# A gather semaphore per head parity and a chunked first top-k search in a whole-model kernel

### What does this kernel compute?

```python
# block 1
q = (layernorm(x) @ Wq).reshape(B, N, 16, 16).transpose(0, 2, 1, 3)
k, v = context @ Wk, context @ Wv              # 4096 rows, the same split into heads
attn = softmax(einsum('bhid,bhjd->bhij', q, k) * 16 ** -0.5)
x = x + (attn @ v) @ Wo
...
# block 4
Q = (x_text @ Wq).reshape(Bb, Tt, 4, 32)
K = (x_vision @ Wk).reshape(Bb, 4096, 4, 32)
scores = einsum('bthd,bghd->bhtg', Q, K) / sqrt(32)
topv, topi = top_k(scores, 32)
probs = softmax(topv)                          # put back at topi, zero elsewhere
attn_mean = attn.mean(axis=1)
c_t = einsum('btg,bgd->btd', attn_mean, x_vision @ Wv)
...
```

### Which lines change?

The transfers of the gathers count on one of two semaphores, by parity of the head, where they counted on one. The copy of sums of head h waits until the gather of head h - 2, which read the same half of `ostage`, has landed; before, it waited for the gather of head h - 1. The final additions wait on both semaphores. In block 4, the search of the first piece waits chunk by chunk, for the copies of 512 scores, where it waited for all eight; the other seven pieces wait as before.

```diff
-                    sp.dma_start(opart[f, h // 8, g, 0, :], st[0:HD, :]).then_inc(S("o_in"), 16)
+                    sp.dma_start(opart[f, h // 8, g, 0, :], st[0:HD, :]).then_inc(S(f"o_in{h % 2}"), 16)
                     sp.dma_start(opart[f, h // 8, g, 1, :], st[HD:HD + 1, :].unsqueeze(1).broadcast_to([1, HD, T]))\
-                        .then_inc(S("o_in"), 16)
+                        .then_inc(S(f"o_in{h % 2}"), 16)
...
-            for name, n in (("uv_ready", 1), ("primed", 1), ("sin_ready", 2), ("K_staged", 1), ("K_out", 16), ("o_in", 128)):
+            for name, n in (("uv_ready", 1), ("primed", 1), ("sin_ready", 2), ("K_staged", 1), ("K_out", 16), ("o_in0", 128), ("o_in1", 128)):
                 nc.vector.sem_inc(S(name), n)
...
                     if i == SLOTS + LATE - 1:
-                        keep_head(p * 2, 0)
-
-            def keep_head(h, k):
+                        keep_head(p, 0)
+
+            def keep_head(pair_of, k):
+
+                h = pair_of * 2 + k
 
                 dve.wait_ge(S("pv_done"), h * SLOTS + (SLOTS + BUFS))
-                dve.wait_ge(S("o_in"), h * 128 + 128)
+                dve.wait_ge(S(f"o_in{k}"), pair_of * 128 + 128)
                 nc.vector.tensor_copy(ostage[0:O_ROWS, k, :], bank(6 + k)[0:O_ROWS, 0:T]).then_inc(S("o_staged"), 1)
...
             def finish(m):
 
-                dve.wait_ge(S("o_in"), 128 * (8 * m + 8) + 128)
+                for k in range(2):
+                    dve.wait_ge(S(f"o_in{k}"), 128 * (4 * m + 4) + 128)
...
             def find(n):
 
                 a, k8 = Asc[:, n % 3, :], m8[:, n % 2, :]
-                dve.wait_ge(S("A_copied"), CH * (n + 1))
                 for c in range(M // PART):
+                    if n == 0 and c % (512 // PART) == 0:
+                        dve.wait_ge(S("A_copied"), c * PART // 512 + 1)
+                    elif c == 0:
+                        dve.wait_ge(S("A_copied"), CH * (n + 1))
                     last = nc.vector.max(cand[:, 8 * c:8 * c + 8], a[:, PART * c:PART * (c + 1)])
```

More of the change, by code:

```diff
@@ L1489, in _ @@
                 slots(p + 1, 0, LATE)
-                keep_head(p * 2 + 1, 1)
+                keep_head(p, 1)
             slots(PAIRS - 1, LATE, 2 * SLOTS, True)
             def finish(m):
-                dve.wait_ge(S("o_in"), 128 * (8 * m + 8) + 128)
+                for k in range(2):
+                    dve.wait_ge(S(f"o_in{k}"), 128 * (4 * m + 4) + 128)
                 link(tt(opart[:, m, 0:2], opart[:, m, 0:2], opart[:, m, 2:4], ALU.add))
@@ L1501, in _ @@
             finish(0)
-            keep_head(H - 1, 1)
+            keep_head(PAIRS - 1, 1)
             finish(1)
```

### Where does the old version spend its time?

The page is one execution under the profiler, slowest core; times in us unless marked ns, Lnnn a source line. Parts: engine busy times, 40 slices in busy tenths (PEclk is TensorE's granted clock), DMA queues, the critical chain, the costliest instruction groups (busy, mean ns, idle before and its releaser), DMA issues.

```text
span 957.8 us, 12047 instructions
## 1 busy us (share of the span) xinstructions
PE 624.1 (65%) x3989; PEld 425.8 (44%) x3994; DVE 662.6 (69%) x1417; ACT 443.8 (46%) x746; POOL 244.1 (25%) x183
## 2 busy tenths in 40 slices
PE   5866500169999998994572238565466086748998
PEld 2355400136666665562331124222144073638997
DVE  3889956967877776763488343999996945236776
ACT  2358636615665655564031024445637230235664
POOL 3046635610000000000335200003430200007996
PEclk9878755558999999998685557877779589768999
DMA  8000393050546555333800400000000009500000
GB/s 211 2 23 3 45 123 46 4 68 7 67 60 77 69 61 69 87 99 113 257 0 0 132 0 1 0 1 0 1 1 0 0 33 427 220 0 1 2 1 12
DMA packets 33867, 55.68 MB, mean 58 GB/s; under 512 B 13417, under 2 KB 28521, under 8 KB 31601
## 3 DMA queue, kind: packets, MB, share of 16 engines
q1 hardware_dynamic: 33744, 54.91, 26.8%
q10 hardware_dynamic: 64, 0.03, 0.0%
HBM read 38.90 MB, written 1.31 MB: 42 GB/s over the span
## 4 chain that ended last, share of the span: by engine, by line
DVE 27%; PE 12%; ACT 4%; issue 4%; POOL 3%; DVEq 0%; ACTq 0%; POOLq 0%
DVE y L1642 6%; DVE EB L1684 3%; POOL prod L1254 3%; PE PS L798 2%; DVE m L1646 2%; DVE h_part L1790 2%; DVE euc L1806 2%; DVE zT L1648 2%; ACT h_part L1021 1%; DVE hw L1807 1%; PE PS L809 1%; DVE euc L1805 1%; PE PS L688 1%; PE PS L855 1%; PE PS L895 1%
## 5 line engine op out<-in xcount | busy, mean ns | idle before, releaser
L1012 ACT ACTIVATE prob<-PS 128x512 f32<-128x512 f32 x256 | 139.0, 595 | 90.5 <-PE PS L593 90.1
L1436 DVE TENSOR_REDUCE mxp<-PS 128x1 f32<-128x1024 f32 x128 | 150.7, 1219 | 27.5 <-PE PS L585 26.6
L593 PE MATMUL PS<-qst,kst 128*128 128x256 f32 x512 | 93.7, 305 | 2.6 <-ACT prob L1012 2.6
L593 PEld LDWEIGHTS PS<-qst,kst 128*128 128x128 f32 x512 | 77.2, 193 | 37.5 <-ACT prob L1012 29.6
L585 PE MATMUL PS<-kst,qst 128*128 128x512 f32 x256 | 81.4, 442 | 1.5 <-DVE mxp L1436 1.5
L574 PE MATMUL PS<-UV 128*16 128x16 f32 x512 | 16.3, 186 | 96.2 <-POOL UV L1225 60.1
L1642 DVE MAX8 y<-Asc 128x8 f32<-128x64 f32 x512 | 65.6, 208 | 15.5 <-ACT Asc L1077 15.3
L1271 POOL TENSOR_TENSOR AM<-AM,EB 128x4096 f32<-128x4096 f32 x4 | 35.5, 8864 | 150.5 <-ACT EB L1102 150.5
L610 PE MATMUL PS<-prob,vst 128*17 128x256 f32 x1024 | 69.3, 389 | 0.9 <-ACT prob L1012 0.9
L1241 POOL MEMSET wraw<- 64x512 f32 x1 | 0.5, 519 | 259.1 <-DVE zT L1499 259.1
L895 PE MATMUL PS<-z_part,gu_part 128*128 128x256 f32 x432 | 61.9, 295 | 5.7 <-POOL gu_part L1281 5.6
(11 more groups left out here) (340 smaller groups left out, 1329.6 us busy)
## 6 DMA issues: line engine op xcount, KB each, us to landing
kst<-k_hi SPq DMA_DIRECT2D x32, 256.0 KB, 6.5
gup<-in_gupT_dram SPq DMA_DIRECT2D x4, 2048.0 KB, 24.0
kst<-k_lo SPq DMA_DIRECT2D x16, 256.0 KB, 8.7
down<-in_downT_dram SPq DMA_DIRECT2D x4, 1024.0 KB, 25.9
ctxn<-in_ctx_dram SPq DMA_DIRECT2D x1, 3072.0 KB, 10.9
ctxT<-in_ctxT_dram SPq DMA_DIRECT2D x4, 512.0 KB, 5.7
opart<-ostage SPq DMA_DIRECT2D x128, 16.0 KB, 2.1
ctxT<-in_ctxT_dram SPq DMA_DIRECT2D x1, 2048.0 KB, 13.5
```

Source lines behind the costliest of these rows:

```text
L593: last = nc.tensor.matmul(bank(4 + j % 2)[:, u * T:(u + 1) * T], kst[:, h // 2 % STACKS, (2 * j + u) * P:(2 * j + u + 1) * P], qst[:, h % ...
L1012: nc.scalar.activation(prob[:, i % BUFS, :], bank(4 + i % 2), ACT.Exp, scale=HD ** -0.5)\
L1436: nc.vector.reduce_max(mxp[:, n, s:s + 1], PS[:, 2 * (s % 2):2 * (s % 2) + 2, :].rearrange("p a b -> p (a b)"), AX).then_inc(S("s_free"), 1)
```

### How long did it take before?

| quantity | value |
|---|---|
| time, median of 3 executions (lowest to highest) | 957.47 us (953.81 to 958.39) |
| profiled execution: time, span of the trace | 959.58 us, 957.8 us |
| busy share of the span: TensorE, VectorE, ScalarE, GpSimd | 65%, 69%, 46%, 25% |
| loop of block 1, from the first to the last copy of sums | 234.45 to 444.89 us |
| copy of sums (L1474) idle until a gather landed | 15.0 us in 9 times, longest 2.7 us |
| one gather transfer, issue to landing, median | 2.1 us |
| the 64 MAX8 of a piece at L1642, in each of the pieces 0 to 3 | 8.20 to 8.21 us |

### What happened to the run time?

Change in run time: -1.6%.

The changed kernel takes 942.46 us (median, 940.12 to 943.66) where the kernel before takes 957.93 us beside it: ratio 0.9841, 95% interval 0.9802 to 0.9879, so by the ratio 15.2 us less (11.6 to 19.0), 1.6%. The profiled execution took 942.67 us, its span is 940.9 us; before, these were 959.58 and 957.8.

A forecast was written before the change was run, and what follows sets the result against it. Ten heads of the first attention at the free pace, 131.5 us instead of 146.87, bounded that gain at 15.4 us; 10 were expected. With 7.2 us from the search, 957.5 - 10 - 7.2 = 940 us, between 932 and 948.

The forecast's parts named there:

- The sum: Whole kernel: 957.5 us less 10 us in the first attention and 7.2 us in the second gives 940 us.
- 10 us from the heads of block 1: First attention: some 9 us earlier at the scores of head 14, about 1 us more behind that point.
- The chance of 0.95 given to "faster": Whole kernel: chances given were faster 0.95, same 0.04, slower 0.01.
- The step that failed: First attention, head 14: TensorE waits for queries where it waited for maxima, so scores begin only some 9 us earlier.
- the pace of the queue: First attention: the queue sending gathers and query loads issues without a gap, is itself slow, and isn't touched by the change.
- The case named against the forecast: Key and query loads hold every head at the old pace, TensorE's clock falls: about 957 us; chance of same 0.04.
- The term of the search: Second attention, first piece's search: all but the last chunk hides behind the copies, 7.2 us of 8.21 us.
- It reached the end: Second attention: VectorE is nearly always busy through the eight pieces, so the search's 7.2 us should reach the end.

### Why the prediction of 940 us was right, and which step of it was not

**The sum held.** Forecast were 10 us from the heads of block 1 and 7.2 us from the search of block 4, 940 us in all. Measured were 942.46 us, 15.2 us less than before. The chance of 0.95 given to "faster" fits a gain clear of zero, as measured (1.2 to 2.0%); 2% is reached neither by the forecast itself (1.8%) nor by the measured median. The two traces differ by 16.9 us: 11.2 at the first search (its copies start at 572.40 us instead of 583.56), 17.05 at the second (591.71 instead of 608.76), and no more than that at the end. Of the 11.2 about 1.3 were there ahead of any part that the change touches (copy of head 2 at 259.42 instead of 260.75).

**Main cause in block 1: the copies of sums no longer stand behind a queue that runs late.** Before, the copy of a head waited for the gather of the head before, 15.0 us in 9 copies; the maxima behind it came late, and TensorE waited for their row. With the semaphores split, none of these waits is left, and heads 2 to 12 take 137.13 us instead of 146.87. A second profile of each loop, with only one of the two parts changed, has 137.90 and 143.73 us, so the gain of the loop is 5.8 to 9.7 us. With the semaphores split alone the kernel took 949.2 us, 6.9 us less (3.4 to 10.4).

**Why the gather was late at all.** Three stack loads of 256 KB stand ahead of the query loads and the gather in the same queue; here are the stages of one head before, up to the first transfer of the gather:

```profile
376.84 1.22 SPq L338 DMA_DIRECT2D kst<-k_hi  x2
378.11 1.74 SPq L338 DMA_DIRECT2D kst<-k_lo  x1
379.89 5.61 SPq L338 DMA_DIRECT2D qst<-q_scratch  x3
385.54 0.41 SPq L396 DMA_DIRECT2D qst<-rows_scratch  x1
386.00 0.51 SPq L405 DMA_DIRECT2D opart<-ostage  x1
```

The copy was made at 378.37; its gather began 7.6 us later (7.5 to 8.9 us in heads 2 to 10). With an eighth of the columns in the stack loads the three query loads took 1.23 to 1.50 us to issue instead of 5.61, the gather began 0.44 to 1.96 us after the start of its copy, and even with one semaphore no copy waited: heads 2 to 12 took 131.69 us, against 132.03 with two. So the semaphore didn't cost time by itself; it passed on the backlog of the queue.

**The step that failed: what TensorE waits for afterwards.** The forecast held that 10 of the possible 15.4 us would come (ten heads at 13.15 us, the pace where nothing waits, instead of 14.69), because the queue that sends the gathers keeps its slow pace and TensorE would then wait for queries still on their way. The wait was another one, so that the amount came out this close (9.7 us in this pair of profiles) is partly luck. In the changed kernel the queries of head 14 are issued until 380.65 us and would be in by about 383, by the 2.1 us that a gather transfer takes; the first scores with them start at 387.35, so by this estimate they were some 4.6 us early:

```profile
380.24 0.41 SPq L396 DMA_DIRECT2D qst<-rows_scratch  x1
...
387.35 1.20 PE L585 MATMUL PS<-kst,qst 128*128 128x512 f32 x4
```

What held heads 7 to 11 was the row of maxima, 2 KB, sent by ScalarE's queue. It isn't issued by the late queue, but it came in late while that queue's stack loads were on their way. The changed kernel's timelines of SyncE's issue, ScalarE's issue and TensorE, for one head:

```profile
356.87 1.22 SPq L338 DMA_DIRECT2D kst<-k_hi  x2
...
359.89 0.56 ACTq L1003 DMA_DIRECT2D qst<-rows  x1
...
366.33 0.74 PE L593 MATMUL PS<-qst,kst 128*128 128x256 f32 x4 [0.83 <-DMA qst<-rows]
```

The scores start 6.4 us after the row was sent, and 9.46 us after the stack loads began. In the other three heads that wait, this second distance is 9.46, 9.57 and 9.74 us: the row comes in at about the time when the stack loads are through (the third of them is issued 1.26 us after the first and lands 8.4 us later by the median, 9.7 us in all by this estimate). Before, the two fell apart: the row of head 10 went out at 352.77, 6.6 us after its stack loads had begun at 346.20, and TensorE didn't wait for it. Shortening the stack loads took the wait away and brought the loop from 137.13 to 132.03 us.

What held of that step is the pace of the queue. In the changed kernel SyncE issues from 244 to 395 us without a gap above 0.4 us, and its stack loads begin 14.1 us apart (from 257.53 to 328.14 us, five heads), while the heads take 13.2. So the row of maxima goes out ever sooner after them: 7.6 us for head 4, 3.9 us for head 8, where no matmul waits for it yet, 3.3 us and less from head 9 on, where TensorE waits. From there the stack loads begin 14.5 us apart and the heads take 14.4. Start of the stack loads and issue of the row for head 8, then two later starts of stack loads:

```profile
314.03 1.22 SPq L338 DMA_DIRECT2D kst<-k_hi  x2
...
317.92 0.56 ACTq L1003 DMA_DIRECT2D qst<-rows  x1
...
328.14 1.22 SPq L338 DMA_DIRECT2D kst<-k_hi  x2
...
371.59 1.22 SPq L338 DMA_DIRECT2D kst<-k_hi  x2
```

The queue thus sets the pace of the last heads, as the forecast feared, but through the row and not through the queries. Nor did it quite keep its pace: over eight heads its stack loads began 14.75 us apart before (258.85 to 376.84) and 14.26 after the change (257.53 to 371.59). The case named against the forecast, every head at the old pace and a falling clock, didn't come: heads 2 to 7 went at 13.2 us, and the granted clock was 1.00 through heads 2 to 12.

The Trainium skill says in "DMA: Bandwidth & Descriptors", section "Issuing engines are not separate DMA queues", that transfers of different issuing engines run on the same 16 DMA engines and interleave; the trace agrees that they aren't independent, with 6.1 to 7.2 us from issue to use in these four heads. The same page of the Trainium skill, section "Queues, rings and completion order", says that an engine takes turns between the queues it has work for, packet by packet; by that alone the data of a row could get in between the stack loads. The trace doesn't show when the data came, only that TensorE didn't go on before 9.46 us after the start of the stack loads. Whether the row was held in the DMA engines or on its way to them (its issue took 0.56 us, the median of all heads, but the query loads of SyncE are issued until about the same time, 365.47 in the example) is open: short stack loads end both.

**The term of the search was a little too large.** 7.2 us were forecast; the search itself gave 7.1 (its end was 8.24 us after the last copy, and is 1.14 after it now). Of these, 5.9 reach the start of the second search (17.05 less the 11.16 of the first copy). TensorE has the count of the scores that the first search kept (L821, for which VectorE waits before it goes on) in its queue behind the scores of the second piece, which now aren't done when the count is asked for: VectorE waits for it 0.97 us instead of 0.35, and the stretch up to the second search takes 8.59 us instead of 7.93. Another 0.55 us went where the eight copies came a little slower (8.98 us from the first to the last at a granted clock of 0.85; 8.43 at 0.90 before). That isn't the search's doing: with the semaphores split alone and the search as before it took 8.95 us too. With the search alone changed the kernel took 949.49 us, 6.6 us less (3.5 to 9.7), an interval that includes the 7.2.

**It reached the end,** as forecast, because VectorE is the engine that sets the pace behind it: the chain of work that ended last runs through the searches, and the 64 instructions of the pieces alone make up 5.2% of the span on it after the change. Of the 17.05 us at the second search, 16.9 are left at the end.

### What carries over to other kernels?

A wait on a transfer is worth following to the queue that issues it: here the transfer took 2 us, and its issue came 7.5 us or more after the copy, behind bulk loads, so any copy tied to it took over the queue's lateness. Freeing one wait shows the next one on the same resource, so bound the gain by the pace of a stretch in which nothing waits (13.15 us per head), compare it with the pace of the queue itself (14.0 to 14.7 us per head here), and look for every small transfer that must land within a head, also those of other queues. When a search over many pieces sets the pace, its first piece can start with the first chunk of its input; all but the last chunk was hidden.

### What did the runs show of the hardware that was not expected?

A transfer of 2 KB issued by one queue could be used only 6.1 to 7.2 us after its issue when another queue had begun three loads of 256 KB 2.5 to 3.3 us before it; with loads of 32 KB no wait for it was left.

The same code ahead of the loop took up to 4.6 us more or less: the first copy of sums is at 234.45 us before, 232.80 in the changed kernel, 229.83 with only the search changed. The TensorE clock rises from its lower to its higher level (1.2 and 2.4 GHz, a granted clock of 0.50 and 1.00) at another time in each: between 210 and 225 us the granted clock was 0.55 in the kernel before, 0.66 in the changed one and 0.81 with only the search changed. In the windows of the kernel before (us, busy times of the engines with instructions, granted clock, DMA share, GB/s) it also fell inside the loop, here after TensorE had idled 1.90 us for a row of maxima:

```profile
393.20:395.00 1.80, 1.25 (x16) 0.62 (x8) 1.69 (x3) 1.19 (x3) 0.00 (x0) 1.00 0.12 34
396.00:401.00 5.00, 4.66 (x28) 2.53 (x28) 3.47 (x6) 1.09 (x2) 0.00 (x0) 0.66 0.27 74
401.00:410.00 9.00, 9.00 (x88) 6.50 (x84) 6.60 (x7) 6.29 (x12) 0.00 (x0) 1.00 0.35 135
```

In the same kernel it had also fallen to 0.64 between 366 and 369 us, after 2.50 us of idling, and with only the search changed it fell once, to 0.50 between 333 and 335 us, after 1.73 us; there it stayed at 1.00 after 2.35 us of idling. In the two kernels with split semaphores and full stack loads it was 1.00 through heads 2 to 12.

The head of the windows above took 14.41 us without a wait for a gather (393.21 to 407.62), 1.3 us more than a head in which nothing waits; with only the search changed the same head took 12.85 us at a granted clock of 1.00. So, as an estimate, 1.3 us or a little more of what the loop gained in this pair of profiles is one drop of the clock that the change took away along with the idle time; no run tells the two apart.
